# Softmax maxima turned four heads at a time, gate logits in four column tiles, and P times V once per head pair

## What was changed

- Maxima are computed four heads ahead of the slot. Every fourth slot, one transpose of a `[128, 16]` tile turns the maxima of four heads, ScalarE copies the 16 rows of 128 (negated) to `m_rows`, and a transfer of the sync queue places them in row 96 of `qst`. Four slots of maxima alone precede the first batch.
- P times V of a head pair is one run of eight products at step 1 of every even slot.
- The gate's four products of 8 columns each, which were accumulated one after the other at four steps, become four products of 32 columns (8 used) in four column tiles of one output, at one step; the matmul that turns the logits also sums the four parts. The routing steps after it move four steps earlier.

```diff
-        LOGITS_AT = [divmod(52 + 2 * k, KB) for k in range(KT)]
-        TAKE_LOGITS_AT, TURN_LOGITS_AT, SCORES_AT, EXP_AT, MASK_AT = [divmod(59 + n, KB) for n in range(5)]
+        LOGITS_AT = divmod(53, KB)
+        TAKE_LOGITS_AT, TURN_LOGITS_AT, SCORES_AT, EXP_AT, MASK_AT = [divmod(55 + n, KB) for n in range(5)]
...
+        AHEAD = GH
...
+            for h in range(H - AHEAD, H):
+                slot(-1, h)
...
+                def place_m_rows():
+
+                    n = h // GH
+                    sp.wait_ge(m_row_ready, NG * b + n + 1)
+                    sp.dma_start(f32(qst[SK:SK + 1, GH * n:GH * n + GH, :]), f32(m_rows[:, n % 2, :])).then_inc(m_row_placed[n % 2], 16)
...
+                if h % GH == 0 and group_exists(b, h // GH):
+                    place_m_rows()
                 if h % GH == 0 and group_exists(b, h // GH - 2):
                     spread_recip()
...
-                    if kb == 2 and head_exists(b, h - 1):
-                        act.wait_ge(m_turned, u)
-                        act.activation(qst[SK:SK + 1, (h - 1) % H, :], turn_ps[0:1, :], ACT.Copy, scale=-1.0).then_inc(m_row_ready, 1)
+                    if kb == 2 and h % GH == 0 and group_exists(b, h // GH):
+                        n = h // GH
+                        act.wait_ge(m_turned, NG * b + n + 1)
+                        at_least(act, m_row_placed[n % 2], 16 * groups_of_parity(b, n) - 16)
+                        act.activation(m_rows[:, n % 2, :], turn_ps[0:GH * KB, 0:P], ACT.Copy, scale=-1.0).then_inc(m_row_ready, 1)
...
-                        if kb == 0:
-                            pe.wait_ge(m_row_ready, w + 1)
+                        if kb == 0 and hw % GH == 0:
+                            n = (h - 2) // GH
+                            pe.wait_ge(m_row_placed[n % 2], 16 * groups_of_parity(b, n))
...
-                    if kb == 1 and head_exists(b, h - 1):
-                        pe.wait_ge(max_done, KB * u)
-                        at_least(pe, m_row_ready, u - 1)
-                        for c in range(KB):
-                            last = pe.transpose(turn_ps[0:1, c * P:c * P + P], m_cols[:, (h - 1) % 2, c:c + 1], ident)
-                        last.then_inc(m_turned, 1)
-                    if kb == 3 and h % 2 == 1 and head_exists(b, h - 3):
-                        pair_values(b, h, h - 3, 0)
-                    if kb == 3 and h % 2 == 0 and head_exists(b, h - 4):
-                        pair_values(b, h, h - 4, 2)
+                    if kb == 1 and h % GH == 0 and group_exists(b, h // GH):
+                        n = h // GH
+                        pe.wait_ge(max_done, KB * (u + AHEAD))
+                        at_least(pe, m_row_ready, NG * b + n)
+                        pe.transpose(turn_ps[0:GH * KB, 0:P], m_cols[:, n % 2, :], ident).then_inc(m_turned, 1)
+                    if kb == 1 and h % 2 == 0 and head_exists(b, h - 4):
+                        pair_values(b, h, h - 4)
...
-                last = pe.matmul(work_ps[0:E, :], gw[:, k, :], x2t[:, k, :], start=(k == 0), stop=(k == KT - 1))
+                for k in range(KT):
+                    last = pe.matmul(work_ps[HD * k:HD * k + HD, :], gw_wide[:, k, :], x2t[:, k, :], start=True, stop=True)
```

More of the change, by code:

```diff
@@ L361, in attend_and_route @@
         gw = sb("gw", [P, KT, E])
+        gw_wide = sb("gw_wide", [P, KT, HD])
+        pick_logits = sb("pick_logits", [P, 3, E])
         cst = sb("cst", [P, consts.shape[1]])
@@ L379, in attend_and_route @@
         v_ones = [sb(f"v_ones_{i}", [P, KB, HALF, 2 * HD]) for i in range(2)]
-        m_cols = sb("m_cols", [P, 2, KB])
+        m_cols = sb("m_cols", [P, 2, GH * KB])
+        m_rows = sb("m_rows", [GH * KB, 2, P], F32R)
         p_exp = sb("p_exp", [P, 2, 2, KB, S])
@@ L398, in attend_and_route @@
         x2t = wo_raw
-        logits_t = sb("logits_t", [E, S])
+        logits_t = sb("logits_t", [P, S])
         rt = sb("rt", [P, 12, TT, E])
@@ L467, in attend_and_route @@
         recip_spread = [sem(f"recip_spread_{i}") for i in range(2)]
+        m_row_placed = [sem(f"m_row_placed_{i}") for i in range(2)]
+        picks_ready = sem("picks_ready")
         def at_least(eng, semaphore, value):
@@ L521, in run @@
                     slot(b, h)
-            with eng.Fori(2, B) as b:
+            with eng.Fori(2, B - 1) as b:
                 for h in range(H):
                     slot(b, h)
+            for h in range(H):
+                slot(B - 1, h)
             for h in range(H):
@@ L555, in slot @@
             def slot(b, h, prefetch=True):
-                first, tail = isinstance(b, int) and b == 0, isinstance(b, int) and b >= B
+                first, tail = isinstance(b, int) and b <= 0, isinstance(b, int) and (b >= B or b < 0)
                 u, c = H * b + h, b - 1
@@ L744, in _ @@
             dve.memset(f32(row_pick[:]), 0.0).then_inc(bias_ps_ready, 1)
-            dve.wait_ge(bias_ps_ready, 8)
+            dve.memset(gw_wide[:], 0.0).then_inc(bias_ps_ready, 1)
+            dve.wait_ge(bias_ps_ready, 9)
+            dve.tensor_copy(gw_wide[:, :, 0:E], gw[:]).then_inc(picks_ready, 1)
+            for i in range(2):
+                dve.tensor_tensor(pick_logits[:, i, :], ident[:, 2 * i * HD:2 * i * HD + E], ident[:, (2 * i + 1) * HD:(2 * i + 1) * HD + E], ALU.add).then_inc(picks_ready, 1)
+            dve.wait_ge(picks_ready, 3)
+            dve.tensor_tensor(pick_logits[:, 2, :], pick_logits[:, 0, :], pick_logits[:, 1, :], ALU.add).then_inc(picks_ready, 1)
             for row in (0, HD):
@@ L759, in slot @@
             def slot(b, h):
-                first, tail = isinstance(b, int) and b == 0, isinstance(b, int) and b >= B
+                first, tail = isinstance(b, int) and b <= 0, isinstance(b, int) and (b >= B or b < 0)
                 u, c = H * b + h, b - 1
                 for kb in range(KB):
-                    if not tail:
-                        dve.wait_ge(smax_done, KB * u + kb + 1)
-                        if kb == 0:
-                            at_least(dve, m_turned, u - 1)
-                        dve.tensor_reduce(m_cols[:, h % 2, kb:kb + 1], smax_ps[:, kb % 2, :], AX_X, ALU.max).then_inc(max_done, 1)
+                    if head_exists(b, h + AHEAD):
+                        n, j = divmod(h + AHEAD, GH)
+                        dve.wait_ge(smax_done, KB * (u + AHEAD) + kb + 1)
+                        if kb == 0 and j == 0:
+                            at_least(dve, m_turned, NG * b + n - 1)
+                        dve.tensor_reduce(m_cols[:, n % 2, KB * j + kb:KB * j + kb + 1], smax_ps[:, kb % 2, :], AX_X, ALU.max).then_inc(max_done, 1)
                     if h % GH == 0 and kb == 1 and group_exists(b, h // GH - 2):
@@ L786, in slot @@
                             at_least(dve, logits_turned, c)
-                            dve.tensor_copy(logits_t[:], work_ps[0:E, :]).then_inc(logits_t_ready, 1)
+                            dve.tensor_copy(logits_t[:], work_ps).then_inc(logits_t_ready, 1)
                         if (h, kb) == SCORES_AT:
@@ L901, in _ @@
             pe.wait_ge(const_loaded, 96)
-            pe.wait_ge(bias_ps_ready, 10 + KT)
+            pe.wait_ge(bias_ps_ready, 11 + KT)
+            pe.wait_ge(picks_ready, 4)
             for k in range(KT):
@@ L912, in slot @@
                     blk = slice(kb * P, kb * P + P)
-                    if not tail:
+                    if head_exists(b, h + AHEAD):
+                        ahead, hf = divmod(h + AHEAD, H)
                         if kb == 0 and h % GH == 0:
-                            pe.wait_ge(stack_loaded[h // GH], 32 * GH * b + 32 * GH)
-                        at_least(pe, max_done, KB * u + kb - 1)
-                        pe.matmul(smax_ps[:, kb % 2, :], qst[0:SK, h, blk], kst[0:SK, h, :], start=True, stop=True).then_inc(smax_done, 1)
+                            pe.wait_ge(stack_loaded[hf // GH], 32 * GH * (b + ahead) + 32 * GH)
+                        at_least(pe, max_done, KB * (u + AHEAD) + kb - 1)
+                        pe.matmul(smax_ps[:, kb % 2, :], qst[0:SK, hf, blk], kst[0:SK, hf, :], start=True, stop=True).then_inc(smax_done, 1)
@@ L941, in slot @@
                             turn_x2(b, TURN_AT.index((h, kb)))
-                        if (h, kb) in LOGITS_AT:
-                            gate_logits(b, LOGITS_AT.index((h, kb)))
+                        if (h, kb) == LOGITS_AT:
+                            gate_logits(b)
                         if (h, kb) == TURN_LOGITS_AT:
@@ L947, in slot, with pair_values @@
                         rank(b - 1)
-            def pair_values(b, h, h0, kb0):
+            def pair_values(b, h, h0):
                 i = h0 % H // 2
@@ L953, in pair_values @@
                 par = h0 // 2 % 2
[L954 to L959, removed]
+                at_least(pe, o_staged, pairs_before(b, h0))
+                if hv == 0:
+                    pe.wait_ge(v_ready[half], b + 1)
```

(18 more changed lines are left out.)

## The program it belongs to

```python
scores = jnp.einsum('bhqd,bhkd->bhqk', Q, K) / np.sqrt(D_K)
attn = jax.nn.softmax(scores, axis=-1)
ctx = jnp.einsum('bhqk,bhkd->bhqd', attn, V)
x = x + jnp.tanh(g_xattn[0]) * (ctx @ w_o.T + b_o)
...
scores = jax.nn.softmax(layernorm(x) @ gate_w.T, axis=-1)
top_scores, sel = jax.lax.top_k(scores, 2)
out = x + jnp.tanh(g_ffn[0]) * grouped_swiglu(...)
```

## The kernel as it stood

| What | us |
|---|---|
| median of three runs | 4688.13 |
| profiled execution, its own time | 4685.17 |
| its span | 4683.5 |
| TensorE busy in the span | 4486.8 |
| stretch 950 to 2060 us, inside attention | 1110.00 |
| TensorE busy in that stretch | 1055.57 |
| VectorE busy in that stretch | 662.65 |
| ScalarE busy in that stretch | 611.09 |
| TensorE waiting for VectorE's maxima in that stretch, 23 waits | 37.2 |
| TensorE waiting for `ot_lo` in that stretch, 11 waits | 13.8 |

### Its profile

The page is one execution under the profiler, slowest core; times in us unless marked ns, Lnnn a source line. Parts: engine busy times, 40 slices in busy tenths (PEclk is TensorE's granted clock), DMA queues, the critical chain, the costliest instruction groups (busy, mean ns, idle before and its releaser), DMA issues.

```text
span 4683.5 us, 76050 instructions
## 1 busy us (share of the span) xinstructions
PE 4486.8 (96%) x26378; PEld 3472.8 (74%) x26379; DVE 1995.0 (43%) x3930; ACT 1679.4 (36%) x3184; POOL 696.5 (15%) x542
## 2 busy tenths in 40 slices
PE   8999979999999999997599999999999999999999
PEld 7788834444444544444599999999999999999998
DVE  5545446555665565664323222323232232323322
ACT  2222245555555555553223222323232232323222
POOL 0000011221222222222211100202111020201100
PEclk9999989999999999998799999999999999999999
DMA  6666564444444444442411211312112121311111
GB/s 216 191 208 217 181 168 132 143 130 143 139 141 142 138 136 132 138 140 74 150 35 32 81 36 32 83 38 81 35 33 81 36 85 29 92 27 32 35 27 31
DMA packets 264552, 470.84 MB, mean 101 GB/s; under 512 B 46151, under 2 KB 64967, under 8 KB 264520
## 3 DMA queue, kind: packets, MB, share of 16 engines
q1 hardware_dynamic: 221480, 349.33, 25.9%
q0 software_dynamic: 43040, 121.13, 10.1%
HBM read 276.23 MB, written 176.82 MB: 97 GB/s over the span
## 4 chain that ended last, share of the span: by engine, by line
PE 51%; DMA 0%; DVE 0%; issue 0%; SPq 0%; ACT 0%; POOL 0%; ACTq 0%; POOLq 0%; DVEq 0%
PE up_ps L1338 11%; PE up_ps L1340 11%; PE up_ps L1339 11%; PE down_ps L1352 6%; PE down_ps L1354 6%; PE down_ps L1353 5%; PE turn_m_ps L1322 1%; DMA rows<-pad 0%; DMA xg<-rows 0%; DMA ident_m<-in_ident_dram 0%; POOL out_dram L1178 0%; DVE up_lo L1280 0%; ACT L1220 0%; ACT up_hi L1220 0%; SPq L1141 0%
## 5 line engine op out<-in xcount | busy, mean ns | idle before, releaser
L1338 PE MATMUL up_ps<-xt_hi,up_hi 128*128 128x256 f32 x4416 | 1238.4, 280 | 5.5 <-DVE up_lo L1280 5.5
L1340 PE MATMUL up_ps<-xt_lo,up_hi 128*128 128x256 f32 x4416 | 1233.9, 279 | 0.0
L1339 PE MATMUL up_ps<-xt_hi,up_lo 128*128 128x256 f32 x4416 | 1233.6, 279 | 0.0
L768 DVE TENSOR_REDUCE m_cols<-smax_ps 128x1 f32<-128x512 f32 x1024 | 678.4, 684 | 593.0 <-PE smax_ps L918 580.3
L1338 PEld LDWEIGHTS up_ps<-xt_hi,up_hi 128*128 128x128 f32 x4416 | 830.1, 188 | 9.1 <-issue 5.9
L1340 PEld LDWEIGHTS up_ps<-xt_lo,up_hi 128*128 128x128 f32 x4416 | 831.5, 188 | 0.0
L1339 PEld LDWEIGHTS up_ps<-xt_hi,up_lo 128*128 128x128 f32 x4416 | 827.2, 187 | 3.2
L703 ACT ACTIVATE p_exp<-st_ps 128x512 f32<-128x512 f32 x1024 | 597.3, 598 | 633.8 <-PE st_ps L925 626.0
L1299 DVE TENSOR_TENSOR h_raw<-gated_half,up_ps 128x256 f32<-128x256 f32 x552 | 232.5, 421 | 1123.9 <-ACT gated_half L1239 1123.6
L1239 ACT ACTIVATE gated_half<-up_ps 128x256 f32<-128x256 f32 x552 | 211.5, 383 | 946.8 <-PE up_ps L1340 945.7
L1178 POOL DMA_INDIRECT out_dram<-y,id_u x138 | 214.4, 1554 | 2029.1 <-DVE y L1289 1986.1
(11 more groups left out here) (172 smaller groups left out, 5477.6 us busy)
## 6 DMA issues: line engine op xcount, KB each, us to landing
xg<-rows SPq DMA_DIRECT2D x70, 512.0 KB, 4.0
qst<-q_parts SPq DMA_DIRECT2D x128, 256.0 KB, 4.0
kst<-k_parts SPq DMA_DIRECT2D x128, 256.0 KB, 4.1
up_raw<-in_w_dram POOLq DMA_DIRECT2D x32, 1024.0 KB, 9.0
ctx_raw<-in_ctx_t_dram SPq DMA_DIRECT2D x16, 1024.0 KB, 6.6
x_tok<-in_x_dram SPq DMA_DIRECT2D x16, 1024.0 KB, 8.7
k_parts<-kst_hi SPq DMA_DIRECT2D x64, 256.0 KB, 6.1
k_parts<-kst_lo SPq DMA_DIRECT2D x64, 256.0 KB, 5.4
```

The costliest lines, as they stand in the source:

```text
L768: dve.tensor_reduce(m_cols[:, h % 2, kb:kb + 1], smax_ps[:, kb % 2, :], AX_X, ALU.max).then_inc(max_done, 1)
L1338: pe.matmul(out, up_hi[:, w, k, cols], xt_hi[:, k, :], start=(k == 0), stop=False)
L1339: pe.matmul(out, up_lo[:, w, k, cols], xt_hi[:, k, :], start=False, stop=False)
L1340: last = pe.matmul(out, up_hi[:, w, k, cols], xt_lo[:, k, :], start=False, stop=(k == KT - 1))
```

## Timing with the edit

The edit cost 2.1% of the run time.

The kernel became slower: 4788.43 us (median of four runs, 4779.32 to 4789.45) against 4688.33 us before (now the median of four), a ratio of 1.0210 with a 95% interval of 1.0197 to 1.0223. The profiled execution took 4787.81 us, its span was 4786.1 us.

The account below looks back on a forecast made before the run. TensorE was taken to set the pace in attention (busy 1055.57 of 1110.00 us); transposes 35 plus gate 45 minus waits 32 gave about 48 us less, 4640 us, 8 times in 10 between 4560 and 4725.

Parts of the forecast that it names:

- What the transposes and the gate's products return: TensorE in attention: removed transposes pay about 35 us, only where projection and layer norm fill slots; gate's column tiles about 45.
- the four slots of maxima ahead of the first batch: Earlier start of the maxima: a cost set against the gains, put at a few us.
- the quarter that was estimated: Gate's products on TensorE, side by side in four column tiles: a quarter of 4.1 us a batch, returning about 49 us.
- Plain slots keep their period, paced by VectorE: Slots with scores and P times V alone: bound by VectorE's four reductions, 2.66 us, at about the old period.
- The new waits: Attention: uncovered routing chain, and sync queue's row placing delayed by the reciprocals' round trip; 2 us a batch, 32 us.
- The way to the other side that was named: Waits of two us in each of 64 groups, 128 us against 80 gained: 4736 us; slower by over 0.2% given 0.28.

## Looking back

### Why the prediction was wrong

The main cause of the measured +2.1% is the run of P times V every second slot, together with the early place of the routing chain (a slot is the work of one head of one batch). Both uncover VectorE's long chains of small instructions for layer norm and routing: TensorE waits for the maxima that stand behind them, and its clock falls to half after such waits. With P times V in two half runs again, and the rest of the change as it is, the kernel took 4614.69 us, 174 us less than the 4788.43 of the change; with the routing steps at their old places and the run kept, 4696.55 us; with both undone, 4590.25 us, 198 us less.

Where the time went shows in the slots' mean length over twelve batches, from one slot's first transposed scores product to the next slot's, before the change, after it, and with both undone. Slots 1 to 6, which hold little beside scores and P times V, took 28.3, 29.2 and 28.4 us together; slots 7 to 10, with the output projection, 30.4, 30.2 and 28.1; slots 11 to 15, where VectorE's chains of layer norm and routing lie, 30.8, 38.1 and 26.0. The change lost its time in the last five slots.

Step by step, by ratios to the kernel before (1% is 47 us):

- **What the transposes and the gate's products return, forecast as 80 us:** the maxima four heads ahead and the column tiles alone made the kernel faster by 2.17%, 102 us. The mechanism was right: the plain slots gained nothing (28.3 and 28.4 us), the others did, as forecast. The size was a fifth too low, and more by what the four slots of maxima ahead of the first batch cost: forecast as a few us, they put off the first transposed scores product by 12 us (from 629.5 to 641.8 us in the changed kernel). The gate's products fell from 47.1 to 11.7 us in 1110 us, the quarter that was estimated.
- **Plain slots keep their period, paced by VectorE:** right. Two of them took 8.87 us after the change and 9.10 before, with VectorE's eight reductions, 5.25 us, filling the time between two runs.
- **The new waits, forecast as 2 us a batch, 32 us:** this term failed, in place and in size. The run and the early routing steps cost 198 us; in the mean of the twelve batches it is 14.1 us a batch, 12.1 of them in slots 11 to 15, by waits and by the half clock behind them. The prediction looked to the sync queue: the row transfer, and the reciprocals that it delays. No wait of TensorE's matmuls on the row transfer shows in 1110 us of the changed kernel. The wait on `ot_lo` (the low part of the attention output, made by GpSimd from the reciprocals and the stacked results of P times V) rose only from 13.8 to 22.0 us, and not by the reciprocals: of the 42 waits of GpSimd ahead of that work 38 ended with the stacked results and 4 with the reciprocals, where it was 23 and 21 of 44 before. What rose in the changed kernel is TensorE's wait on VectorE's maxima, from 37.2 to 98.4 us. The prediction did say that no run would hide the routing chain, but gave it only a part of 2 us a batch; that wait alone was 5.6 us in every batch between 1000 and 2000 us. It overlooked the layer norm's chain in slot 11, which a half run used to cover, and GpSimd's work beside the routing chain at its new place.
- **The clock:** the sum had no term for it. Spare matmuls put where TensorE waits, whose results nothing reads and which shorten no wait (the raw scores products around the routing chain start 6.38 us apart with them, 6.35 without), took the changed kernel from 4788.43 to 4700.69 us (ratio 1.0210 to 1.0037) and its granted clock in attention from 0.88 to 0.98. With the routing steps at their old places they took it from 4696.55 to 4635.74 us (1.0018 to 0.9898) and the clock from 0.89 to 0.98.

The parts add up when they are taken in this order. Maxima ahead and column tiles: -2.17%, -102 us. The run of P times V, with TensorE's waits filled by spare matmuls: +1.15% (0.9783 to 0.9898), 54 us. The early routing steps, waits filled as well: +1.39% (to 1.0037), 65 us. The half clock, by leaving the filling out: +1.73% (to 1.0210), 81 us. The split between the last part and the two before it is a bound: time that the filling itself costs stands in those two and belongs to the last. In another order the parts differ, because run and early steps make each other worse: beside half runs the early steps cost only 24 us (4614.69 against 4590.25). The run alone in the kernel before took 4780.94 us, as much as the whole change, but by another way: there ScalarE has 6.55 us of work behind each run, a copy of maxima in every slot included, and two plain slots take 10.43 us.

The way to the other side that was named, 2 us in each of 64 groups at the row transfer and the reciprocals, gave 4736 us; the slower kernel was seen, but neither wait came at that size.

Why the run has this effect: a half run, 1.9 us at the end of every slot, keeps TensorE at work while VectorE gets through its steps of layer norm or routing and works off the raw scores in the two buffers. A run of 3.65 us at step 1 of even slots covers nothing that stands in slot 11 or at the end of slot 14. In one batch the layer norm's steps cost waits of 1.24, 0.66 and 1.50 us with the run and one of 0.66 us with halves. That the clock falls by the uncovered chains, and not by the narrow products of the run themselves, follows from the filling: the run is there all the same, and the clock stays at 0.98.

The Trainium skill, "TensorE: Matmul & The Clock Gate", section on the HAM clock gate, says that the half rate is the default and activity releases it; the trace agrees, as matmuls put into the waits bring the clock from 0.88 to 0.98.

### What to carry to other kernels

When an in-order engine with a short lead (here two scores buffers) is paced by another, a block of work that needs nothing from that other engine is a cover, as P times V was for VectorE's chains; before such blocks are joined or moved, list the long chains of the other engine and see what stands behind each. Price a new wait at TensorE twice: its own length, and what the work behind it takes at half clock, which was at least 81 us of some 200 us lost here. Changes that were made together are best run apart: two parts of this one were worth 102 us, and the other two cost twice that.

### What the runs showed of the hardware

- The clock fell behind waits that looked small. In the kernel with the routing steps put back, one wait of 2.20 us on `ot_lo` was followed by matmuls 0.43 us apart in place of 0.23, as its timeline of TensorE shows; in the kernel before, 1.08 us at the same place was not. The length of a wait alone does not decide it: in the kernel before, 1.68 us on `ot_lo` (at 1025.30 us) was followed by the half clock and 1.66 us (at 1323.20) was not, and with the routing steps put back another wait of 2.20 us (at 1135.84) was not.

```profile
1527.68 0.79 PE L1005 MATMUL work_ps<-wo_hi,ot_hi 128*128 128x512 f32 x1 [2.20 <-POOL ot_lo L685]
1528.27 0.63 PE L1006 MATMUL work_ps<-wo_hi,ot_lo 128*128 128x512 f32 x1
1528.70 0.63 PE L1007 MATMUL work_ps<-wo_lo,ot_hi 128*128 128x512 f32 x1
```

- Beside a GpSimd subtraction, a VectorE step with two inputs of 32 columns took 1.27 us in place of 0.19, in most batches: the median of 16 is 1.269 us in the changed kernel and 0.191 us in the one before. In the batch read GpSimd started at 1535.07 us and VectorE at 1535.10. The Trainium skill, "SBUF — State Buffer", section "Who interferes with whom", says that a VectorE instruction with two inputs in SBUF contends with a GpSimd instruction that reads SBUF, and that the second to issue waits for the first to end; the trace agrees, with ends at 1536.37 us for VectorE and 1536.33 us for GpSimd.
- The four gate products of a batch, as products of 32 columns in four column tiles, took 11.7 us of TensorE's time in 1110 us (eleven batches, 1.06 us each); as products of 8 columns at four steps of the batch they took 47.1 us (eleven and a half batches, 4.1 us each).
